# Four graph layers on one core: joins of layer 2 one tile further back, edge sort with four places shown two batches ahead

**Profiler page.** One profiled execution on the slowest core, in us unless ns is written; L12 is line 12 of the kernel. 1 busy time (PEld: TensorE's weight loads), 2 busy tenths in 40 slices (PEclk: granted clock), 3 DMA queues, 4 the chain that ended last, 5 costly groups with the idle time before them and its releaser, 6 DMA issues.

```text
span 3915.6 us, 95408 instructions
## 1 busy us (share of the span) xinstructions
PE 2895.1 (74%) x23184; PEld 2453.1 (63%) x23185; DVE 2508.7 (64%) x7127; ACT 1512.1 (39%) x4309; POOL 1866.2 (48%) x2267
## 2 busy tenths in 40 slices
PE   8455444444369968877997888888899976777996
PEld 6233322222269837777994477777778966776995
DVE  7666666666657785554776655555556777554666
ACT  0111000000024455555773332222246437887665
POOL 4777777777743317775332433333332005775000
PEclk9999999999999989998997899999999988998998
DMA  6444444444469707886980134444357826876884
GB/s 218 145 145 145 146 146 146 147 147 147 135 215 290 245 22 273 277 282 222 291 278 6 64 138 142 140 144 143 130 164 223 273 83 220 276 273 199 282 287 124
DMA packets 419028, 721.53 MB, mean 184 GB/s; under 512 B 68624, under 2 KB 198169, under 8 KB 417932
## 3 DMA queue, kind: packets, MB, share of 16 engines
q1 hardware_dynamic: 330492, 494.35, 41.1%
q0 software_dynamic: 88464, 226.43, 15.3%
HBM read 481.26 MB, written 285.09 MB: 196 GB/s over the span
## 4 chain that ended last, share of the span: by engine, by line
PE 34%; POOL 22%; issue 16%; DMA 11%; DVE 8%; ACT 4%; SPq 2%; DVEq 2%; POOLq 1%; ACTq 0%
POOL slots L742 18%; PE ps L1357 17%; DMA gbuf<-ring_raw,to_blk 8%; PE ps L1391 5%; DMA ring_raw<-gbuf 3%; POOL gbuf L796 3%; DVE memory L1831 3%; PE ps L1393 2%; ACT ring_raw L971 2%; PE ps L1232 2%; PE ps L1403 2%; PE ps L1438 1%; PE ps L1429 1%; SPq L493 1%; SPq L614 1%
## 5 line engine op out<-in xcount | busy, mean ns | idle before, releaser
L796 POOL DMA_INDIRECT gbuf<-ring_raw,to_blk x774 | 754.4, 975 | 860.5 <-DVE ring_raw L1822 401.9
L742 POOL DMA_INDIRECT slots<-ring_raw,idx_edges x782 | 751.1, 960 | 242.4 <-issue 242.4
L1357 PE MATMUL ps<-ring_raw,memory 128*128 128x128 f32 (+2 forms) x6576 | 787.0, 279 | 84.4 <-DVE memory L1790 49.2
L1357 PEld LDWEIGHTS ps<-ring_raw,memory 128*128 128x128 f32 x6576 | 765.9, 193 | 113.2 <-issue 61.8
L1391 PE MATMUL ps<-memory 128*128 x3096 | 552.9, 274 | 103.7 <-DVE memory L1831 87.0
L1790 DVE TENSOR_TENSOR memory<-dst_lane,lane_ids 128x512 f32<-128x512 f32 x774 | 541.5, 700 | 73.8 <-POOL dst_lane L760 51.1
L1268 PE MATMUL ps<-memory 128*49 128x343 bf16 (+6 forms) x784 | 263.5, 490 | 387.9 <-DVE memory L1686 386.5
L1393 PE MATMUL ps<-memory 128*128 x3096 | 536.7, 220 | 0.0
L1800 DVE TENSOR_TENSOR memory<-memory,ps 128x128 f32 (+2 forms) x1032 | 293.5, 284 | 315.3 <-PE ps L1357 302.5
L927 ACT ACTIVATE memory<-lane_ids,dst_lane 128x128 f32<-128x128 f32 x1032 | 331.0, 395 | 400.0 <-PE ps L1357 259.8
L1268 PEld LDWEIGHTS ps<-memory 128*49 128x49 bf16 x784 | 113.9, 159 | 530.5 <-DVE memory L1686 301.7
(11 more groups left out here) (275 smaller groups left out, 4566.9 us busy)
## 6 DMA issues: line engine op xcount, KB each, us to landing
ring_raw<-gbuf SPq DMA_DIRECT2D x669, 268.0 KB, 3.5
ring_raw<-in_edge_attr SPq DMA_DIRECT2D x111, 448.0 KB, 4.1
ring_raw<-slots SPq DMA_DIRECT2D x153, 272.0 KB, 4.0
zr<-lane_rows SPq DMA_DIRECT2D x87, 384.0 KB
zt<-lane_rows SPq DMA_DIRECT2D x87, 384.0 KB
memory<-lane_rows SPq DMA_DIRECT2D x84, 384.0 KB, 4.9
memory<-slots SPq DMA_DIRECT2D x105, 272.0 KB, 3.9
memory<-gbuf SPq DMA_DIRECT2D x105, 268.0 KB, 3.8
```

The costliest lines, as they stand in the source:

```text
L742: pool.indirect_dma_start(edges, bass.IndirectOffsetOnAxis(idx_edges[0:n, u, j:j + 1], 0), edge_rows[0:n, u, j, :], None).then_inc(scatter ...
L796: pool.indirect_dma_start(gbuf, bass.IndirectOffsetOnAxis(to_blk[:, t:t + 1], 0), node_rows[:, r, :], None, bounds_check=NBLK - 1, oob_is_ ...
L1357: ins = pe.matmul(bank(r % 3, width), hots[:, r, j * P:(j + 1) * P], rows[:, j, 0:width], start=j == 0, stop=j == BLK - 1)
```

**Starting point.**

| what | value |
|---|---|
| time, median of 3 | 3914.29 us |
| profiled execution: time, span | 3917.37 us, 3915.6 us |
| busy in the span: PE, DVE, ACT, POOL | 2895.1, 2508.7, 1512.1, 1866.2 us |
| mean granted TensorE clock | 0.959 |
| edge sort, middle 960 us (120 to 1080): PE, DVE, ACT, POOL busy | 439.41, 629.48, 94.05, 728.44 us |
| layer 2's gather: first and last matmul of L1391 start | 2203.3 us, 2861.5 us |
| in it, 2600 to 2700: PE, DVE, ACT, POOL busy | 85.03, 57.92, 23.24, 38.04 us, clock 1.00 |

**Reference program.**

```python
msg_input = jnp.concatenate([x[src], x[dst]], axis=-1)
all_msgs = jnp.einsum('ec,tch->eth', msg_input, Wmsg) + bmsg          # 3 edge types
messages = jnp.take_along_axis(all_msgs, edge_type[:, None, None], axis=1)[:, 0]
agg = segment_sum(messages, dst, N) / jnp.maximum(count, 1.0)
h = jnp.concatenate([x, agg], axis=-1) @ Wupd + bupd
x = layernorm(x + x + gelu(layernorm(h) * gamma + beta))
```

**Patch.** In the edge sort the source one-hots, bases, counts and ranks get four places instead of two (three of the one-hot places lie in the second half of the sort's lists), a batch is shown, counted and its counts copied two batches ahead instead of one, and `next_bases` runs on its own, one batch behind `show`. In layer 2 the join that follows the one-hots of tile r is that of tile r - 2 instead of r - 1. The arithmetic is the same.

```diff
@@ -237,19 +237,22 @@
         hot1 = hot1_f.bitcast(BF16).rearrange("p (s k g c) -> p s k g c", s=HRING, k=2, g=GROUPS)
         hot2_f, at = work(0, ARING * GROUPS * CB)
         hot2 = hot2_f.bitcast(BF16).rearrange("p (s k g c) -> p s k g c", s=ARING, k=2, g=GROUPS)
-        src_hot_f, at = work(2 * GROUPS * HB, CB * P)
-        src_hot = src_hot_f[0:GROUPS].bitcast(F16).rearrange("p (s n) -> p s n", s=2)
+        last_hot_f, at = work(2 * GROUPS * HB, CB * P // 2)
+        src_hot = [(v if v is last_hot_f else B[:, 4 * COLS + v * (CB * P // 2):4 * COLS + (v + 1) * (CB * P // 2)])[
+            0:GROUPS].bitcast(F16) for v in (0, 1, 2, last_hot_f)]
+        assert 3 * CB * P // 2 <= 2 * COLS
         next_f, at = work(at, GROUPS)
         next_rows = next_f[0:GROUPS]
-        bases_f, at = work(at, 2 * 2 * GROUPS)
-        bases = bases_f[0:GROUPS].bitcast(F16).rearrange("p (s k w) -> p s k w", s=2, k=2)
-        counts_f, at = work(at, CB * GROUPS)
-        counts = counts_f[0:GROUPS].bitcast(F16).rearrange("p (s n) -> p s n", s=2)
+        bases_f, at = work(at, ARING * 2 * GROUPS)
+        bases = bases_f[0:GROUPS].bitcast(F16).rearrange("p (s k w) -> p s k w", s=ARING, k=2)
+        counts_f, at = work(at, ARING * CB * GROUPS // 2)
+        counts = counts_f[0:GROUPS].bitcast(F16).rearrange("p (s n) -> p s n", s=ARING)
         prod_f, at = work(at, CB * 2 * GROUPS)
         prod = prod_f.rearrange("p (j k g) -> p j k g", j=CB, k=2)
         junk_f, at = work(at, CB * P // 2)
         junk = junk_f.bitcast(BF16).rearrange("p (j n) -> p j n", j=CB)
         src_bc_f, at = work(at, ARING * CB * P // 2)
+        assert at - ARING * CB * P // 2 >= HRING * GROUPS * HB
         src_bc = src_bc_f.bitcast(BF16).rearrange("p (s n) -> p s n", s=ARING)
 
         key_t = work(4242, CB * P // 2)[0][0:KROWS].bitcast(I16).rearrange("p (q n) -> p q n", q=CB)
@@ -312,7 +315,7 @@
         zero_idx = sb("zero_idx", [P, LASTB], U32)
         key_bc = pays_raw[:, COLS * PAY:COLS * PAY + ARING * CB * P // 2].bitcast(I16).rearrange(
             "p (s n) -> p s n", s=ARING)
-        rank = sb("rank", [P, 2, CB])
+        rank = sb("rank", [P, ARING, CB])
         found = sb("found", [P, 2, CB, 2])
         idx_edges = sb("idx_edges", [P, ARING, CB], U32)
         blk_i = sb("blk_i", [P, CB], I32)
@@ -865,15 +868,15 @@
             def take_counts(i, u):
                 r = i * ARING + u
                 act.wait_ge(counted, r + 1)
-                if not (first_of(i) and u < 2):
-                    act.wait_ge(looked, r - 1)
-                    act.wait_ge(bases_ready, r)
-                act.copy(counts[:, u % 2, :], counts_of(u % 2)).then_inc(counts_taken, 1)
+                if not first_of(i):
+                    act.wait_ge(looked, r - (ARING - 1))
+                    act.wait_ge(bases_ready, r - (ARING - 2))
+                act.copy(counts[:, u, :], counts_of(u % 2)).then_inc(counts_taken, 1)
 
             def place_batch(i, u, ahead=True):
                 r = i * ARING + u
                 if ahead:
-                    take_counts(i + (u + 1) // ARING, (u + 1) % ARING)
+                    take_counts(i + (u + 2) // ARING, (u + 2) % ARING)
                 if not first_of(i):
                     act.wait_ge(scattered[u], i * (16 * CB))
                 act.copy(edge_rows[:, u, :, D:D + P_TO], pay8[:, bass.ds(r * CB, CB), 0:P_TO]).then_inc(staged_a, 1)
@@ -889,6 +892,7 @@
             act.wait_ge(keys_t, 2)
             act.copy(src_t, turned_keys(0)).then_inc(src_t_out, 1)
             take_counts(0, 0)
+            take_counts(0, 1)
             act.wait_ge(pays_ready, 7)
             for i in range(2):
                 for u in range(ARING):
@@ -913,7 +917,7 @@
                 for u in range(ARING):
                     place_batch(i, u)
             for u in range(ARING):
-                place_batch(ROUNDS - 1, u, u < ARING - 1)
+                place_batch(ROUNDS - 1, u, u < ARING - 2)
 
 
             def scalar_hots(q, i):
@@ -1273,11 +1277,11 @@
 
             def look_up(u, j):
                 s = u % 2
-                to, hot = looked_up(s)[:, j, 0:2 * GROUPS], src_hot[:, s, j * P:(j + 1) * P]
-                pe.matmul(to, hot, bases[:, s, 0, :], start=True, stop=False, skip_group_check=True)
-                ins = pe.matmul(to, hot, bases[:, s, 1, :], start=False, stop=j == 0, skip_group_check=True)
+                to, hot = looked_up(s)[:, j, 0:2 * GROUPS], src_hot[u][:, j * P:(j + 1) * P]
+                pe.matmul(to, hot, bases[:, u, 0, :], start=True, stop=False, skip_group_check=True)
+                ins = pe.matmul(to, hot, bases[:, u, 1, :], start=False, stop=j == 0, skip_group_check=True)
                 if j:
-                    ins = pe.matmul(to[:, 0:GROUPS], hot, counts[:, s, (j - 1) * GROUPS:j * GROUPS], start=False,
+                    ins = pe.matmul(to[:, 0:GROUPS], hot, counts[:, u, (j - 1) * GROUPS:j * GROUPS], start=False,
                                     stop=True, skip_group_check=True)
                 if j == CB - 1:
                     ins.then_inc(looked, 1)
@@ -1285,7 +1289,7 @@
             def look_up_batch(i, u, ahead=True):
                 r, s = i * ARING + u, u % 2
                 if ahead:
-                    count_batch(i + (u + 1) // ARING, (u + 1) % ARING)
+                    count_batch(i + (u + 2) // ARING, (u + 2) % ARING)
                 pe.wait_ge(src_ready, r + 1)
                 if not (first_of(i) and u < 2):
                     pe.wait_ge(look_used, r - 1)
@@ -1297,6 +1301,7 @@
             pe.wait_ge(src_t_out, 1)
             pe.wait_ge(rows_made, 1)
             count_batch(0, 0)
+            count_batch(0, 1)
             for i in range(2):
                 for u in range(ARING):
                     look_up_batch(i, u)
@@ -1325,11 +1330,11 @@
                 for u in range(ARING):
                     look_up_batch(i, u)
             for u in range(ARING):
-                look_up_batch(ROUNDS - 1, u, u < ARING - 1)
+                look_up_batch(ROUNDS - 1, u, u < ARING - 2)
 
             pe.wait_ge(tile_ready, 1)
             pe.wait_ge(xt_copied, GROUPS)
-            pe.wait_ge(bases_ready, BATCHES + 1)
+            pe.wait_ge(bases_ready, BATCHES)
             pe.wait_ge(counts_taken, BATCHES)
             pe.wait_ge(look_used, BATCHES)
             for k, b in ((0, 5), (1, 1)):
@@ -1673,7 +1678,7 @@
             dve.sem_inc(tables_made, 1)
             dve.wait_ge(tables_turned, 4)
             link(dve.tensor_tensor(base_rows, ps[0:GROUPS, 7, 128:128 + GROUPS], first_b[:, 0, :], ALU.subtract))
-            for s in range(2):
+            for s in range(ARING):
                 link(dve.tensor_copy(bases[:, s, 0, GROUPS:2 * GROUPS], base_rows))
                 mark(dve.tensor_tensor(bases[:, s, 1, GROUPS:2 * GROUPS], base_rows, bases[:, s, 0, GROUPS:2 * GROUPS],
                                        ALU.subtract))
@@ -1687,28 +1692,29 @@
                                   group_e[:, :, :, 0:CB], ALU.is_equal).then_inc(hot2_ready, 1)
 
             def show(i, u):
-                r, s = i * ARING + u, u % 2
+                r = i * ARING + u
                 dve.wait_ge(key_in[u], i * 32 + 32)
-                dve.tensor_scalar(src_hot[:, s, :], src_bc[0:GROUPS, u, :], row64[0:GROUPS, :], None, ALU.is_equal).then_inc(
+                if not first_of(i):
+                    dve.wait_ge(looked, r - (ARING - 1))
+                dve.tensor_scalar(src_hot[u], src_bc[0:GROUPS, u, :], row64[0:GROUPS, :], None, ALU.is_equal).then_inc(
                     src_ready, 1)
                 if not (first_of(i) and u == 0):
                     dve.wait_ge(ranked, r)
                 for j in range(CB):
                     ins = dve.scalar_tensor_tensor(out=junk[:, j, :], in0=key_bc[:, u, j * P:(j + 1) * P], scalar=key_f[:, bass.ds(r * CB + j, 1)],
                                                    in1=earlier, op0=ALU.is_equal, op1=ALU.mult,
-                                                   accum_out=rank[:, s, j:j + 1])
+                                                   accum_out=rank[:, u, j:j + 1])
                 ins.then_inc(ranked, 1)
-                next_bases(i, u)
 
             def next_bases(i, u):
-                r, s = i * ARING + u, u % 2
-                to = bases[:, 1 - s, :, 0:GROUPS]
+                r = i * ARING + u
+                to = bases[:, (u + 1) % ARING, :, 0:GROUPS]
                 dve.wait_ge(counts_taken, r + 1)
                 dve.wait_ge(bases_ready, r + 1)
-                dve.tensor_tensor(next_rows, next_rows, counts[:, s, (CB - 1) * GROUPS:], ALU.add).then_inc(bases_steps, 1)
+                dve.tensor_tensor(next_rows, next_rows, counts[:, u, (CB - 1) * GROUPS:], ALU.add).then_inc(bases_steps, 1)
                 dve.wait_ge(bases_steps, r * 2 + 1)
-                if not (first_of(i) and u == 0):
-                    dve.wait_ge(looked, r)
+                if not first_of(i):
```

(41 more changed lines are left out.)

**Outcome.** New time over old: 0.9744, so faster.

The changed kernel takes 3810.39 us (median of 3 runs, 3803.22 to 3826.43), against 3914.29 us before: 0.9744 of the time, 95% interval 0.9694 to 0.9794. The profiled execution took 3810.39 us (span 3808.6 us, mean granted TensorE clock 0.958, before 0.959).

A forecast was written before the change was run, and what follows sets the result against it. It took GpSimd to pace the edge sort (0 gained) and TensorE's waits for one-hots to cost layer 2 time: 87 + 28 = 115 us, with small issue gaps 3914 - 117, about 3797 us, range 3773 to 3838.

The forecast's parts named there:

- The sort gains nothing, because GpSimd is its limit: Edge sort: GpSimd's scatters and their issue set the pace, so more places and lead give 0, give or take 4 us.
- The order on VectorE, not the distance: Layer 2: VectorE joins, waiting for ScalarE's copy, before making one-hots; joining one tile later lets them start once the tile is gathered.
- TensorE should run without gaps: Layer 2: with the join one tile later, TensorE's waits for one-hots, 87.0 us in 118 gaps, should go.
- a few us of small gaps: A few of the small issue gaps, counted with the 115 us to make the 117 us taken off 3914.
- The gap of 0.87 us: Layer 2, example of TensorE's wait: VectorE had idled 0.53 us for ScalarE, then joins for 0.69 us.
- Slow pairs after a gap, 28 us: Layer 2: after each of 118 gaps three matmul pairs follow at 0.25 us instead of 0.16, estimated at 28 us.
- One tile's time as the threshold: Layer 2: a tile's 12 pairs, about 2.0 us, exceed the 1.56 us of one-hots and join, so TensorE need not wait.
- The clock: Layer 2 and stages behind: a gapless TensorE may be granted a lower clock; partial loss at 0.95 likelier, widening the range upwards.
- The rival: Lower clock from layer 2 on gives back all 115 us, sort's GpSimd loses 1% of 1000 us: 3925 us; slower 0.02.

**Why the prediction was right, and which of its terms were off.**

It forecast 3797 us (3773 to 3838), faster with 0.95; the kernel takes 3810.39 us. The main cause is the one it named: in layer 2 TensorE had stood waiting for one-hots that VectorE made only after the wait for ScalarE's copy of the tile before and after that tile's join. With both moved behind the one-hots the stage fell from 658.2 to 553.3 us. These 104.9 us account for all of the 103.9 us between the medians (3914.29 and 3810.39); with the joins' change alone the kernel took 3813.78 us, 0.9737 of before (0.9713 to 0.9761). Tile by tile, 54 of the 104.9 us were waits for late one-hots, 17 us slow first pairs, 14 us further time between two tiles, and 19.5 us idle time at the first tile of a round of six, which has another cause (below).

- **The sort gains nothing, because GpSimd is its limit: held.** It forecast 0, give or take 4 us. With the sort's change alone the kernel took 1.0008 of before (0.9997 to 1.0019), and the last scatter started at 1106.1 us instead of 1102.7. What the deeper ring did was to exchange one harmless wait for another: VectorE's waits for the scatters fell from 243.3 to 11.2 us, and it now waits 267.4 us for the broadcast sources, which it had not before; ScalarE still waited 756.8 us in all for the scatters (767.1 before):

```profile
DVE memory L1699 <- DMA memory<-src_rows: 267.4, 104, 3.7
...
POOL slots L745 <- issue: 238.3, 781, 0.3
```

  (waits of the changed kernel, 0 to 1200 us: us in total, times, longest.) GpSimd waits for nothing but its own issue, 0.3 us a scatter, save once for ScalarE (3.1 us).

- **The order on VectorE, not the distance: held.** Joining one tile further back, but with the wait for the copy and a join kept where they stood, left the stage at 659.3 us.

- **"TensorE should run without gaps" (87 us of waits in 118 gaps and a few us of small gaps): over-sized.** The idle time before the pairs' first matmuls fell from 103.7 to 30.0 us, by 74 us, not by 87 or more. Taken tile by tile, 54.2 us of it in the kernel before stood in 86 gaps, at the third and the fifth tile of each round of six. These were the waits for late one-hots, and all of them went. The rest, 49.5 us before and 30.0 us after (5.4 us of each at the stage's start), stands at the first tile of a round. The prediction had read all 118 gaps as the join's, and 32 of them, 32.7 us, were of this kind. At such a place the one-hots of one tile follow late, by about 0.5 and by 1.3 to 1.6 us in turn (VectorE in the changed kernel, start and duration in us):

```profile
2408.19 0.88 DVE L1850 TENSOR_SCALAR memory<-zr,row_t 128x512 bf16<-128x512 bf16 x3 [0.46 <-PE ps L1398]
2410.17 0.88 DVE L1850 TENSOR_SCALAR memory<-zr,row_t 128x512 bf16<-128x512 bf16 x3 [0.46 <-PE ps L1398]
2412.65 1.01 DVE L1850 TENSOR_SCALAR memory<-zr,row_t 128x512 bf16<-128x512 bf16 x3 [0.96 <-PE ps L1398]
...
2422.55 0.88 DVE L1850 TENSOR_SCALAR memory<-zr,row_t 128x512 bf16<-128x512 bf16 x3 [0.46 <-PE ps L1398]
2425.90 0.88 DVE L1850 TENSOR_SCALAR memory<-zr,row_t 128x512 bf16<-128x512 bf16 x3 [1.83 <-PE ps L1398]
```

  2410.17 to 2412.65 is 2.48 us where 1.98 is the pitch, and 2422.55 to 2425.90 is 3.35 us. VectorE waits for TensorE there, so the delay is TensorE's. What ends last is the read of the round's tile addresses from a table, which TensorE's own instruction stream makes once a round (TENSOR_LOAD; durations min/median/max in ns, first and last start in us). First the kernel before, then the changed one, then two single reads of the changed one:

```profile
L493 PEldq TENSOR_LOAD <-at_msg x43: 816/1655/2315, 2202.2 to 2845.9; - x43
```

```profile
L496 PEldq TENSOR_LOAD <-at_msg x43: 814/1323/2129, 2201.7 to 2743.1; - x43
```

```profile
L496 PEldq TENSOR_LOAD <-at_msg x1: 1758/1758/1758, 2601.7 to 2601.7; - x1
```

```profile
L496 PEldq TENSOR_LOAD <-at_msg x1: 821/821/821, 2614.9 to 2614.9; - x1
```

  The round's first matmul starts 0.35 us (median) after the end of the read, in both kernels. The read of 1.76 us was followed by a matmul at 2603.78 with 0.96 us of idle time before it, although its one-hots had been done since 2601.76; the read of 0.82 us by the load and the slow pairs at 2616.07, with 0.24 us:

```profile
2616.07 0.10 PEld L1396 LDWEIGHTS ps<-memory 128*128 128x128 bf16 x1 [0.24 <-issue]
2616.08 0.28 PE L1396 MATMUL ps<-memory 128*128 x1
...
2616.32 0.28 PE L1396 MATMUL ps<-memory 128*128 x1
```

  The gap of 0.87 us that the prediction took as its example, before the matmul at 2603.64 us in the kernel before, was of this kind too: its one-hots had ended at 2603.11 and the read at 2603.29, and the 0.53 us of VectorE's wait for ScalarE that it set beside the gap came behind those one-hots, not ahead of them. The turn of the loop is not the cause: with 21 turns in place of 43, and still 43 reads, the stage took 551.5 us. The 43 reads took 75.7 us in all before and 58.8 us after, which is most of the 19.5 us by which the idle time at the first tiles fell; they took 75 to 76 us in each run where the wait, the join or both stayed in the stretch, and 58.5 us with the joins' part alone. Why they became shorter is open, and no run moved them.

- **Slow pairs after a gap, 28 us: near the total of 31 us by luck, and not tied to gaps.** The rest beyond idle time and the steady pitch fell from 43.7 to 12.5 us, by 31 us. In it the slow pairs fell only from 27.2 to 10.2 us, by 17 us, since the first tile of each of the 43 rounds still starts with them; the other 14 us are time from a tile's last pair to the next tile's first that does not count as idle (20.9 to 6.8 us), which the forecast did not have. The 28 us came from 118 visible gaps with three slow pairs each. The runs show that they need no gap. With only the join out of the stretch (stage 605.8 us) or only the wait for the copy (601.7 us) the idle time fell about to half, 53.2 and 48.5 us, but the rest stayed at 42 us. In the latter a tile whose one-hots were ready 0.1 us before its first weight load was due started with no idle time and with pairs at 0.25, 0.24 and 0.19 us. In the changed kernel they are ready about 0.9 us ahead of the tile's first matmul in steady state, and the pairs keep 0.165 us. The trace shows what stands between: TensorE's instruction stream runs one register operation for each matmul of a tile's first three pairs (where the code forms the addresses of the three edge types), and none for the nine pairs behind them. In the changed kernel, all of L1396's, then those of a tile whose matmuls start at 2600.68 us, then those of the one that starts at 2603.78:

```profile
L1396 PEldq FUSED_REGOPS  x774: 37/46/51, 2202.8 to 2754.1; - x194
```

```profile
L1396 PEldq FUSED_REGOPS  x3: 42/46/46, 2599.9 to 2600.4; - x3
```

```profile
L1396 PEldq FUSED_REGOPS  x3: 42/46/46, 2603.7 to 2604.2; - x3
```

  The first of the six starts 0.13 us after the one-hots' end at the earliest, and they follow each other at 0.12 us, so about 0.25 us a pair. With early one-hots they are done before the tile begins; with late ones they pace its first pairs. This is read from the traces; no run left the register operations out.

- **One tile's time as the threshold (about 2.0 us against 1.56 us of VectorE's work): true for this change, not sharp enough as a rule.** The runs with half of the change were forecast by the same reckoning, at no more than 575 us for the stage, since stretches of 1.96 and 1.8 us are shorter than the tile's 1.98. They took 606 and 602. In the second of them (the wait for the copy gone, a join kept) no idle time was left at the third and the fifth tiles. But being in time for the first matmul alone is not enough: against the changed kernel it kept 21.6 us more of slow pairs, 7.3 us more between tiles, and 18.5 us more of idle time at the rounds' first tiles, where its reads took 76.4 us in all. So each of the two things removed was worth about half: 52 and 57 us alone, 105 us together.

- **The clock: no effect on layer 2.** The rival was a lower granted clock once TensorE had no gaps. From 2400 to 2700 us the changed kernel was granted 1.00, its full 2.4 GHz, as the kernel before was; the mean over the span is 0.958 beside 0.959. So neither the slow pairs nor the gain is the granted clock's.

The Trainium skill's page "TensorE: Matmul & The Clock Gate", in the section "Step-by-step: what each phase is for", says that TensorE can take weight loads ahead of matmuls in flight. The trace agrees in that loads and matmuls overlap: in steady state a load starts 0.05 us before its matmul, while the one before is still busy. In the slow pairs it starts 0.01 us before, right behind the register operation.

**What to carry to other kernels.**

When one engine feeds another through two buffers, list all that it does between the release of a buffer and the refill, waits for third engines included, and move behind the refill whatever the refill doesn't need; here that was worth 105 us. The ring of the sort was deepened where the other engines were already ahead of a GpSimd that issued scatter after scatter, and that gave nothing. Aim to have operands ready well before the end of TensorE's current tile: here 0.9 us ahead of the first matmul kept the full pace, as did 0.45 us in the kernel before (its tiles with early one-hots), and 0.1 us before the due load cost three slow pairs without any idle time in the records. Where the profile puts a wait down to an engine that had long been done, look at what the waiting engine's own instruction stream was doing: here it was reading addresses.

**What the runs showed of the hardware that was not expected.**

- A tile's first three pairs (loads and matmuls, one of 256 and one of 128 columns) take 0.25, 0.25 and 0.19 to 0.23 us instead of 0.165 when their one-hots come late, at a granted clock of 1.00 and also where no idle time is seen. Six register operations at 0.12 us each stand ahead of their loads.
- From the end of the one-hots to the first matmul that waits for them 0.23 us pass at the least.
- The read of six addresses by TensorE's instruction stream takes 0.81 to 2.13 us in the changed kernel, about 0.9 and 1.9 us in turn, and the first matmul behind it starts 0.35 us after its end. TensorE loses about 0.5 us and 1.3 to 1.6 us in turn by it once in a round of six tiles, slow pairs included; halving the turns of its loop changed the stage by 1.6 us only.
